# Scan stage of a fused kernel: an order of steps of its own for the last segment, and a new order of the common steps

### What does this kernel compute?

```python
x = _layernorm(x + _L1_attn_ref(x, ...))   # x@W_in, conv, silu, projections, softplus, scan over time, gate, @W_out
x = _layernorm(x + _L1_ffn_ref(x, ...))    # relu(x@Wq1.T + b1) @ Wq2.T + b2, Wq = ternary weights
# the scan, for 512 channels x 16 states, 2 sequences of 2048 rows:
#   h = exp(delta*A)*h + delta*B*xc ;  y = sum_s h*C + D*xc ;  out = (y*silu(z)) @ W_out
```

### What was edited?

The common table `SSM_STEPS` has the same entries in a new order and at other units. The last segment gets a table of its own, `SSM_LAST`, whose entries also tell how many segments back they work (2, 1 or 0); unit 64 there means behind the last unit. In it all of the feed-forward of the segment ahead of the last one, h 0 to 7 and y 0 to 7, is put within the units of the last segment on TensorE; before, h 4 to 7 and y 2 to 7 of it stood behind the last unit. Some of the table (the whole of it is in `SSM_LAST`; "..." marks what is left out) and the code that walks it:

```diff
 SSM_STEPS = {
-           ... (46, "h", 0), (50, "h", 1),
-           (50, "y", 0), (53, "h", 2), (55, "direct", 3), (59, "y", 1), (60, "h", 3)],
+           ... (40, "h", 0), (42, "Z", 3), (46, "y", 0),
+           (53, "h", 1), (55, "direct", 3), (56, "y", 1), (59, "h", 2), (63, "h", 3)],
...
-    "Pool": [(8, "conv", 0), (13, "conv", 1), (15, "conv", 2), (19, "conv", 3), (25, "root", 0), (38, "lost", 0),
-             (38, "part", 0), (38, "lost", 1), (41, "lost", 2), (41, "part", 1), (42, "delta", 0), (44, "root2", 0),
-             (45, "part", 2), (46, "lost", 3), (47, "part", 3), (51, "delta", 1), (54, "delta", 2), (54, "delta", 3),
-             (57, "u", 0), (58, "u", 1), (59, "u", 2), (63, "u", 3)],
+    "Pool": [(8, "conv", 0), (12, "conv", 1), (17, "conv", 2), (19, "conv", 3), (20, "root", 0), (37, "lost", 0),
+             (37, "part", 0), (38, "lost", 1), (38, "part", 1), (40, "lost", 2), (40, "part", 2), (40, "root2", 0),
+             (45, "lost", 3), (48, "delta", 0), (50, "delta", 1), (51, "part", 3), (52, "delta", 2), (53, "delta", 3),
+             (57, "u", 0), (58, "u", 1), (61, "u", 2), (62, "u", 3)],
 }
+SSM_LAST = {
+    "PE": [...
+           (28, "direct", 1, 0), (31, "y", 7, 2), (38, "turn", 0, 1), (41, "direct", 2, 0), (43, "h", 0, 1), (44, "h", 1, 1),
+           (50, "y", 0, 1), (50, "h", 2, 1), (52, "y", 1, 1), (55, "h", 3, 1), (57, "h", 4, 1), (57, "y", 2, 1),
+           (57, "y", 3, 1), (57, "h", 5, 1), (61, "y", 4, 1), (61, "direct", 3, 0), (61, "y", 5, 1), (62, "h", 6, 1),
+           (62, "h", 7, 1), (62, "y", 6, 1), (63, "y", 7, 1), (64, "O", 0, 0), (64, "O", 1, 0), (64, "turn", 0, 0),
+           ...
+    "DVE": [...
+            (64, "F", 0, 1), (64, "skip", 3, 0), (64, "F", 1, 1), (64, "LN2", 0, 1), (64, "O", 0, 0), (64, "O", 1, 0),
+            (64, "LN", 0, 0), (64, "LN", 1, 0), (64, "LN2", 1, 1), (64, "F", 0, 0), (64, "F", 1, 0), (64, "LN2", 0, 0),
+            (64, "LN2", 1, 0)],
...
-            segment(body, engine, NSEG - 1, 1, 2, False)
-            for _, *x in SSM_STEPS[engine]:
-                if place(x) == "late":
-                    body.late(x, NSEG - 2, 0)
-                elif place(x) == "behind":
-                    body.behind(x, NSEG - 1, 1)
-            for _, *x in SSM_STEPS[engine]:
-                if place(x) == "late":
-                    body.late(x, NSEG - 1, 1)
+            last_segment(body, engine, NSEG - 1, 1)
+
+        def last_segment(body, engine, n, v):
+            for k in range(UNITS):
+                body.unit(n, v, k, False)
+                for at, kind, c, back in SSM_LAST[engine]:
+                    if at == k:
+                        if back == 2:
+                            body.late([kind, c], n - 2, v)
+                        elif back == 1:
+                            body.behind([kind, c], n - 1, 1 - v)
+                        else:
+                            body.own([kind, c], n, v)
+            body.finish(n, v, False)
+            for at, kind, c, back in SSM_LAST[engine]:
+                if at == UNITS:
+                    body.behind([kind, c], n - back, v ^ back)
```

More of the change, by code:

```diff
@@ L1146 @@
 SSM_STEPS = {
[5 rows of a table removed]
[L1152 to L1156, removed]
@@ L1157 @@
-    "DVE": [(4, "skip", 3), (15, "O", 0), (19, "O", 1), (19, "LN", 0), (21, "skip", 0), (22, "halo", 0), (23, "P", 0),
-            (23, "LN", 1), (34, "F", 0), (37, "skip", 1), (38, "F", 1), (38, "LN2", 0), (43, "LN2", 1), (53, "skip", 2)],
-    "Pool": [(8, "conv", 0), (13, "conv", 1), (15, "conv", 2), (19, "conv", 3), (25, "root", 0), (38, "lost", 0),
-             (38, "part", 0), (38, "lost", 1), (41, "lost", 2), (41, "part", 1), (42, "delta", 0), (44, "root2", 0),
-             (45, "part", 2), (46, "lost", 3), (47, "part", 3), (51, "delta", 1), (54, "delta", 2), (54, "delta", 3),
-             (57, "u", 0), (58, "u", 1), (59, "u", 2), (63, "u", 3)],
[5 rows of a table added]
@@ new lines @@
+    "ACT": [(2, "relu", 3), (5, "X", 0), (6, "tap", 0), (7, "X", 1), (9, "tap", 1), (10, "X", 2), (11, "relu", 4),
+            (12, "tap", 2), (14, "X", 3), (16, "relu", 5), (16, "gate", 0), (18, "tap", 3), (21, "silu", 0), (22, "relu", 6),
+            (23, "P", 0), (24, "relu", 7), (25, "T", 0), (26, "T", 1), (26, "T", 2), (28, "T", 3), (30, "exp", 0),
+            (32, "one", 0), (34, "back", 0), (36, "apply", 0), (38, "Z", 0), (40, "ln", 0), (42, "Z", 1), (44, "turned", 0),
+            (45, "Z", 2), (46, "relu", 0), (49, "Z", 3), (50, "last", 0), (57, "relu", 1), (62, "relu", 2)],
@@ new lines @@
+    "DVE": [(4, "skip", 3), (15, "O", 0), (18, "O", 1), (19, "LN", 0), (21, "halo", 0), (22, "skip", 0), (23, "P", 0),
+            (23, "LN", 1), (32, "F", 0), (33, "F", 1), (34, "skip", 1), (38, "LN2", 0), (43, "LN2", 1), (53, "skip", 2)],
+    "Pool": [(8, "conv", 0), (12, "conv", 1), (17, "conv", 2), (19, "conv", 3), (20, "root", 0), (37, "lost", 0),
+             (37, "part", 0), (38, "lost", 1), (38, "part", 1), (40, "lost", 2), (40, "part", 2), (40, "root2", 0),
+             (45, "lost", 3), (48, "delta", 0), (50, "delta", 1), (51, "part", 3), (52, "delta", 2), (53, "delta", 3),
+             (57, "u", 0), (58, "u", 1), (61, "u", 2), (62, "u", 3)],
+}
@@ new lines @@
+SSM_LAST = {
[9 rows of a table added]
+    "ACT": [(4, "relu", 3, 2), (10, "relu", 4, 2), (16, "gate", 0, 0), (17, "relu", 5, 2), (22, "relu", 6, 2),
+            (26, "relu", 7, 2), (34, "apply", 0, 1), (41, "turned", 0, 1), (49, "relu", 0, 1), (50, "relu", 1, 1),
+            (50, "last", 0, 2), (56, "relu", 2, 1), (58, "relu", 3, 1), (60, "relu", 4, 1), (61, "relu", 5, 1),
+            (62, "relu", 6, 1), (64, "relu", 7, 1), (64, "apply", 0, 0), (64, "turned", 0, 0), (64, "last", 0, 1),
+            (64, "relu", 0, 0), (64, "relu", 1, 0), (64, "relu", 2, 0), (64, "relu", 3, 0), (64, "relu", 4, 0),
+            (64, "relu", 5, 0), (64, "relu", 6, 0), (64, "relu", 7, 0), (64, "last", 0, 0)],
[6 rows of a table added]
@@ L1767, in behind @@
                                               x2[v][:, 2 * half:2 * half + 2], ALU.add).then_inc(sum_done, 1)
+                        elif kind != "LN":
+                            self.late(x, n, v)
                         elif half == 0:
@@ L1861, in behind @@
                     def behind(self, x, n, v):
-                        layernorm_inverse_root(pool, ln, n, v, half[:])
+                        if x[0] == "root2":
+                            self.late(x, n, v)
+                        else:
+                            layernorm_inverse_root(pool, ln, n, v, half[:])
                     def late(self, x, n, v):
```

### Where does the old version spend its time?

One profiled execution on the slowest core, in us unless ns is written; L12 is line 12 of the kernel. 1 busy time (PEld: TensorE's weight loads), 2 busy tenths in 40 slices (PEclk: granted clock), 3 DMA queues, 4 the chain that ended last, 5 costly groups with the idle time before them and its releaser, 6 DMA issues. The chain is left out here.

```text
span 3000.8 us, 36532 instructions
## 1 busy us (share of the span) xinstructions
PE 2257.4 (75%) x10426; PEld 996.2 (33%) x10427; DVE 1935.0 (64%) x2199; ACT 1509.7 (50%) x2637; POOL 1091.1 (36%) x957
## 2 busy tenths in 40 slices
PE   7469999899999866539999253667777677777657
PEld 4113333333333215426666110122323233232325
DVE  1578778677778304402222517889999888989991
ACT  3006766666766760012222145566858575766442
POOL 2000100101101100030000438878888878787660
PEclk9559999999999988769999566577878878797879
DMA  6950302303300019730111714234342424251510
GB/s 180 117 231 12 41 18 32 38 10 43 41 6 15 13 34 238 202 133 30 33 31 31 251 64 120 70 92 118 73 119 57 120 57 119 57 137 41 138 42 15
DMA packets 172240, 241.32 MB, mean 80 GB/s; under 512 B 39963, under 2 KB 98811, under 8 KB 171148
## 3 DMA queue, kind: packets, MB, share of 16 engines
q1 hardware_dynamic: 161746, 209.11, 29.6%
q10 hardware_dynamic: 7250, 21.80, 1.9%
q0 software_dynamic: 3072, 8.39, 0.8%
HBM read 171.35 MB, written 67.90 MB: 80 GB/s over the span
## 5 line engine op out<-in xcount | busy, mean ns | idle before, releaser
L452 DVE TENSOR_REDUCE att_mx<-att_mx_ps 128x1 f32<-128x1024 f32 (+5 forms) x704 | 662.1, 978 | 227.2 <-PE att_mx_ps L315 147.2
L399 ACT ACTIVATE att_prob<-att_st_ps 128x512 f32<-128x512 f32 (+3 forms) x1280 | 600.5, 537 | 400.4 <-PE att_st_ps L345 390.2
L1837 POOL TENSOR_TENSOR ssm_h<-ssm_du_s,ssm_b_sb 128x512 f32<-128x512 f32 x512 | 635.9, 1270 | 215.9 <-DVE ssm_hc L1725 132.2
L1715 DVE TENSOR_TENSOR_SCAN ssm_h<-ssm_decay,ssm_carry,ssm_h 128x512 f32<-128x512 f32 x448 | 548.5, 1268 | 77.2 <-POOL ssm_h L1837 45.2
L1596 ACT ACTIVATE ssm_decay<-ssm_delta_s,ssm_a_neg 128x512 f32<-128x512 f32 x512 | 350.4, 688 | 302.6 <-DVE ssm_h L1715 287.1
L328 PE MATMUL att_mx_ps<-att_ka,att_qa 96*128 96x512 bf16 (+3 forms) x1280 | 384.7, 377 | 85.1 <-DVE att_mx L452 48.8
L426 POOL TENSOR_SCALAR_AFFINE_SELECT att_prob<-att_prob 128x512 f32<-128x512 f32 x128 | 81.2, 634 | 941.0 <-ACT att_prob L399 941.0
L345 PE MATMUL att_st_ps<-att_qa,att_ka 99*128 99x512 bf16 (+3 forms) x1280 | 380.6, 353 | 33.5 <-ACT att_prob L399 19.8
L358 PE MATMUL att_acc_ps<-att_prob,att_va 128*32 128x512 f32 (+3 forms) x2560 | 301.3, 542 | 4.9 <-POOL att_prob L426 4.9
L1725 DVE TENSOR_TENSOR ssm_hc<-ssm_h,ssm_c_ps 128x2048 f32<-128x2048 f32 x128 | 289.9, 2265 | 6.2 <-PE ssm_y_ps L1473 5.3
L1499 PE MATMUL ssm_f_ps<-ssm_xT,ssmw_w_in 128*128 128x512 f32 x256 | 179.2, 838 | 78.6 <-ACT ssm_sz L1633 38.1
(11 more groups left out here) (201 smaller groups left out, 2626.4 us busy)
## 6 DMA issues: line engine op xcount, KB each, us to landing
ssm_delta_s<-delta_rows SPq DMA_DIRECT2D x128, 256.0 KB, 4.5
ssm_du_s<-du_rows SPq DMA_DIRECT2D x128, 256.0 KB, 6.7
att_qa<-qk_parts SPq DMA_DIRECT2D x48, 256.0 KB, 9.8
moe_w<-in_ew ACTq DMA_DIRECT2D x1, 8192.0 KB, 23.3
ctx_rows<-att_num SPq DMA_DIRECT2D x32, 256.0 KB, 2.0
wo_num<-ctx_rows SPq DMA_DIRECT2D x8, 1024.0 KB, 7.6
wo_inv<-inv_rows SPq DMA_DIRECT2D x32, 256.0 KB, 10.4
moe_w<-in_ew SPq DMA_DIRECT2D x1, 8192.0 KB, 42.0
```

The source lines that it names most:

```text
L399: act.activation(prob[:, e % PRING, c0:SEG], st_ps[:, e % 3, c0:SEG], ACT.Exp, scale=HD ** -0.5).then_inc(exp_done, 1)
L452: dve.tensor_reduce(mx[:, heads[0]:heads[-1] + 1, i, int(t0 > 0)], src, AX.X, ALU.max).then_inc(mx_read, 1)
L1715: dve.tensor_tensor_scan(h[:, k % RING], decay[:, k % DRING], h[:, k % RING], 0.0 if first else carry[:, k:k + 1], ALU.mult, ALU.add).then ...
L1837: pool.tensor_tensor(h[:, k % RING], du_s[:, c % 2, j], b_sb[:, g], ALU.mult).then_inc(drive_done, 1)
```

### How long did it take before?

| | us |
|---|---|
| time, median of 3 (lowest, highest) | 2993.67 (2990.33, 2999.73) |
| profiled execution, its own time | 3002.53 |
| its span in the trace | 3000.8 |
| busy TensorE / VectorE / ScalarE / GpSimd | 2257.4 / 1935.0 / 1509.7 / 1091.1 |
| first scan / last scan starts | 1822.6 / 2923.2 |

### What was predicted before the run?

The prediction took VectorE as nearly the limit within the scan stage, so only its waiting could be won. It summed 2993.7 - 3 (common segments) - 3 (tail) = 2988 us, range 2966 to 3007.

### Did it help?

The edit saved 0.61% of the run time.

The changed kernel took 2977.3 us (median of 4, 2974.97 to 2981.65) against 2994.26 us beside it: a ratio of 0.9939 with a 95% interval of 0.9915 to 0.9963, faster by 11 to 25 us. The profiled execution has a span of 2973.3 us against 3000.8. These two lie 27.5 us apart, the medians 17: the one profiled before took 3002.53 us, longer than each of the four timed ones, and the one profiled after was the shortest of its four, so this pair of traces overstates the gain.

A forecast was written before the change was run, and what follows sets the result against it.

The forecast's parts named there:

- 3 us in the common segments: In the segments run by the common table, the new step order was to win 3 us, with a wide error.
- the right ceiling: VectorE's idle time before scans in seven segments, 45.2 us for drive and 31.3 us for decay: all a reorder can win.
- one chain only: Segment start: serial chain from GpSimd's last deltas over stores and loads, claimed to start within about 1 us of before.
- the two additions: Two more additions in the four units ahead of delta 3, claimed to cost 1.24 us each.
- 3 us in the tail: Behind the last scan: moving ten feed-forward steps ahead of the output projection was to win 3 us.
- six feed-forward steps between units 61 and 63: y4, y5, h6, h7, y6, y7 in the last segment, about 10.4 us, still holding up the output projection, by less.
- the wait in the layer norm: Behind the output projection: the layer norm's wait, formerly filled by feed-forward steps, was claimed to be empty; no separate size.
- The other side: Delta chain or decays delayed 3 us in each of six segments, 18 us outweighing the tail: 3009 us; chance of slower 0.26.

### Why was the prediction right on the time and wrong on where it came from?

The prediction was 2988 us with a range of 2966 to 3007 us, as the sum of 3 us won in the common segments and 3 us behind them, in the tail. Measured were 2977.3 against 2994.3 us, inside the range and faster, as forecast likeliest by a little. The gain is 17 us where the sum had 6; the range, 41 us wide, covers that. The two terms are another matter. (Below, a weighing is VectorE's sum with C, 16 a segment; segments 0 to 6 run by the common table, segment 7 is the last.)

- **Main cause.** The gain is the new order of the common steps, and more than half of it comes from TensorE's and ScalarE's lists, taken together. With the new common table and the old end the kernel took 2980.2 us, 14.7 us under the kernel before by the ratio 0.9951; with the new end alone it took 2998.7 us, ratio 1.0017. With the new lists on TensorE and ScalarE alone it took 2987.6 us, 8.7 us under by the ratio 0.9971: the stretch from the first weighing to segment 6's last fell from 964.4 to 947.1 us, and with the other two engines' lists as well to 940.0 us. The mechanism as the traces show it: ScalarE runs its list in order, and in the old one it stood 81.1 us (of some 790) waiting for TensorE's blocks with decays behind them; with the new common table 33.5 us. The scans' waits for the decay fell with it, from 30.3 to 3.3 us, and those for the drive from 41.1 to 29.1 us. Part of it came back: VectorE now stands 20.1 us waiting for the output projection.
- **"3 us in the common segments" was the mis-sized term.** Traced, it is 24.4 us with the old end and 27.9 us in the changed kernel; the clock gives the common table 14.7 us. The prediction had the right ceiling, 45.2 us of idle time on the drive and 31.3 us on the decay, but then looked at one chain only, the one from the last deltas of GpSimd to the next segment's first drive, and took its standing still for the standing still of the whole. That chain did stand still: from one segment's last weighing to the next one's first it is 10.4, 10.0, 15.2, 14.3, 13.3 and 13.2 us before and 9.7, 10.1, 14.5, 14.7, 13.2 and 13.7 us after. (Of the two additions that it counted as new ahead of the last delta, one, delta 2, stood right ahead of it before as well; that does not touch its conclusion.) The decay's 31.3 us stood in the same sentence and were left unexamined; they are what went.
- **"3 us in the tail" measured nothing, the balance of two effects of over 6 us, of which the prediction had one.** From segment 6's last weighing to the end it is 207.8 us before and 208.1 after. That six feed-forward steps between units 61 and 63 would go on holding up the output projection, by less, is what the trace shows: it starts 12.2 us after the start of the last scan before and 6.6 us after. So is the wait in the layer norm, which stands empty now that the steps run ahead of it: TensorE idles 7.06 us there. What was missed: the steps also hold up the last scan itself, by 6.16 us, through a relu in ScalarE's list ahead of the last decay, so that the projection starts no earlier than before, counted from segment 6's last weighing (143.6 us, before 142.4). That the term was off by only some 3 us is luck. With those six steps put behind the projection, the tail fell to 204.6 us and the kernel to 2970.6 us (by the ratios to the kernel before, 0.9907 and 0.9939, the last step is not clear of the noise).
- **The other side** (the new order loses 3 us in each of six segments, 3009 us) did not come, but lists that do not fit each other can lose far more: with TensorE's new list alone the kernel took 3059.8 us and with ScalarE's alone 3047.7 us, 64 and 52 us more than the kernel before.
- **Single steps did not explain it.** Two moves out of the new list that each removed a visible wait of ScalarE were worth nothing: with the second input block one unit earlier the interval between weighings that holds units 8 to 11 fell by 1.4 us and the next one rose by as much (2996.1 us, against 2996 us for the kernel before beside it); with the last delta block three units earlier the interval with that wait fell and the one ahead of it rose (3000.7 us). My next theory, that TensorE's list is the gain and ScalarE's follows, fell too.

Open: which entries of the two lists matter, and by how much each; only whole lists and two single moves were run, so that the removed waits of ScalarE are the cause is read from traces of whole lists and not shown entry by entry. VectorE's and GpSimd's lists are put at 7 us by subtraction (947.1 to 940.0), not by a run of their own, and the same common table differs between traces by some 4 us (old 964.4 and 960.6; new 940.0, 939.4 and 936.5). And the traces show more than the clock: from the first input block of the scan stage to the end, four traces with the old common table (two of them with one step moved) take 1258 to 1260 us, and with the new one and the old end 1239 us, 20 us less, where the timed ratio gives 15. The stage itself starts anywhere from 1733 to 1744 us in executions whose earlier code is the same, and the three traces with the whole new common table have late starts (1741.4 to 1743.8 us, the other seven 1732.8 to 1740.9); whether that is chance is open. A single trace cannot settle 5 us of the whole time.

### What carries over to other kernels?

Where engines hand small buffers to each other in fixed orders, their lists are one schedule: price a reordering by who stands at the head of each list waiting and what waits behind it, add up all the waits of that kind, and do not judge it by the one chain that is easiest to follow. Taking one wait away in a tight pipeline can just show the next one, as it did twice here; look at the interval behind it before counting the gain. Work moved ahead of the last critical step is only out of the way if it fits into the time there, on the engine that does it and on the one that drains it.

### What did the runs show of the hardware that I had not expected?

The same half of the output projection (16 matmuls of 128x256) took 6.78 us in one kernel and 3.72 us in another. In the kernel with the six steps behind the projection, TensorE had a wait of 2.11 us and one of 0.81 us around a 1.06 us adding-up just ahead of it. The windows of that kernel (length, busy times, then the granted clock as PEclk):

```profile
2894.00:2899.00 5.00, 2.44 (x14) 0.48 (x10) 3.69 (x3) 0.00 (x0) 0.00 (x0) 0.98 0.02 3
2899.00:2903.00 4.00, 3.64 (x9) 2.93 (x10) 0.30 (x1) 0.00 (x0) 0.00 (x0) 0.50 0.00 0
2907.00:2911.00 4.00, 4.00 (x19) 3.54 (x20) 0.25 (x1) 0.00 (x0) 0.00 (x0) 1.00 0.00 0
```

The granted clock is 0.98 in the first, 0.50 in the second and 1.00 in the third, the two levels being 1.2 and 2.4 GHz (0.50 and 1.00). The Trainium skill's page "TensorE: Matmul & The Clock Gate" says in its Part 1, on the HAM clock gate, that the throttled state is the default and that activity releases it; the trace agrees, with the fall after a stretch in which TensorE worked 2.44 of 5.00 us and the rise under the projection. Here it cost 3.06 us on the path to the end, a good quarter of what starting the projection 11.2 us earlier had won.

The changed kernel pays the same way for the wait that its new end leaves empty. After the 7.06 us of idle time ahead of the turn, the turn and the first up-product took 1.97 and 3.44 us, at a granted clock of 0.55 from 2924 to 2931 us; in the kernel before, where feed-forward steps filled that wait, they took 1.07 and 1.98 us. That is some 2.4 us in the tail that the prediction did not price. The changed kernel, then the kernel before:

```profile
2924.21 1.97 PE L1581 MATMUL ssm_fy_ps<-all_ident_f,ssm_x 128*128 128x128 f32 x8 [7.06 <-ACT ssm_x L1705]
2927.30 3.44 PE L1600 MATMUL ssm_g_ps<-ssm_x3T,ffnw_w 128*128 128x512 f32 x4 [1.11 <-ACT ssm_x3T L1714]
```

```profile
2955.24 1.07 PE L1550 MATMUL ssm_fy_ps<-all_ident_f,ssm_x 128*128 128x128 f32 x8 [1.48 <-DVE ssm_x L1784]
2957.41 1.98 PE L1569 MATMUL ssm_g_ps<-ssm_x3T,ffnw_w 128*128 128x512 f32 x4 [1.11 <-ACT ssm_x3T L1683]
```
